# Attention values in larger groups of key tiles, with seven probability buffers

**Profile.** One profiled execution on the slowest core, in us unless ns is written; L12 is line 12 of the kernel. 1 busy time (PEld: TensorE's weight loads), 2 busy tenths in 40 slices (PEclk: granted clock), 3 DMA queues, 4 the chain that ended last, 5 costly groups with the idle time before them and its releaser, 6 DMA issues.

```text
span 537.0 us, 6566 instructions; the slowest of 8 cores (533.2 to 537.0 us)
## 1 busy us (share of the span) xinstructions
PE 527.5 (98%) x2325; PEld 329.2 (61%) x2325; DVE 368.3 (69%) x566; ACT 300.4 (56%) x519; POOL 257.9 (48%) x144
## 2 busy tenths in 40 slices
PE   6999999999999999999999899999999999999997
PEld 4478666556655666545788675755565566555466
DVE  4677727776777578858772864487678767874873
ACT  2563759456845775472155746765586558546410
POOL 3620390956197629480061009375908790957000
PEclk9899999999999999999999999999999999999999
DMA  8120010100010100021010001020001000000004
GB/s 225 51 80 0 2 39 11 49 1 20 16 45 5 54 21 0 11 89 41 0 40 0 1 0 39 1 62 0 21 0 60 0 21 2 19 0 21 0 1 156
DMA packets 8960, 16.18 MB, mean 30 GB/s; under 512 B 2144, under 2 KB 5216, under 8 KB 8928
## 3 DMA queue, kind: packets, MB, share of 16 engines
q1 hardware_dynamic: 8784, 15.50, 9.3%
q10 hardware_dynamic: 144, 0.26, 0.1%
HBM read 10.51 MB, written 2.10 MB: 23 GB/s over the span
## 4 chain that ended last, share of the span: by engine, by line
PE 95%; DVE 1%; DMA 1%; ACT 1%; issue 0%; POOL 0%; SPq 0%; POOLq 0%
PE bank L983 30%; PE bank L1170 22%; PE bank L1155 13%; PE bank L1052 12%; PE bank L1160 11%; PE bank L1014 3%; PE bank L1058 2%; DMA x_res<-x 1%; PE bank L1070 1%; DVE q_lm L748 0%; PE bank L1078 0%; PE bank L1064 0%; DVE stats L772 0%; ACT q_hh L623 0%; ACT k_h L623 0%; ACT k_lh L633 0%
## 5 line engine op out<-in xcount | busy, mean ns | idle before, releaser
L756 DVE TENSOR_REDUCE mx<-bank 128x1 f32<-128x512 f32 x256 | 163.7, 683 | 59.3 <-PE bank L1052 55.6
L692 ACT ACTIVATE probs<-bank 128x512 f32<-128x512 f32 x256 | 143.4, 598 | 88.3 <-PE bank L1160 81.9
L565 POOL TENSOR_TENSOR sum_pool<-sum_pool,probs 128x1024 f32<-128x1024 f32 x68 | 162.7, 2393 | 7.3 <-ACT probs L692 2.5
L1170 PE MATMUL bank<-probs,v_sb 128*64 128x512 f32 x512 | 124.4, 605 | 0.0
L565 POOL TENSOR_TENSOR sum_pool<-sum_dve,probs 128x1024 f32<-128x1024 f32 x14 | 33.2, 2371 | 178.7 <-ACT probs L692 165.6
L1155 PE MATMUL bank<-q_hh,k_lh 128*128 128x512 f32 x256 | 107.2, 419 | 0.0
L1160 PE MATMUL bank<-q_lm,k_h 65*128 65x512 f32 x256 | 101.6, 397 | 0.0
L1052 PE MATMUL bank<-k_lh,q_hh 128*128 128x512 f32 x256 | 82.4, 406 | 1.9 <-ACT q_hh L631 1.5
L1155 PEld LDWEIGHTS bank<-q_hh,k_lh 128*128 128x128 f32 x256 | 48.3, 189 | 40.7 <-issue 18.7
L1170 PEld LDWEIGHTS bank<-probs,v_sb 128*64 128x64 f32 x512 | 30.9, 136 | 57.7 <-issue 30.2
L1052 PEld LDWEIGHTS bank<-k_lh,q_hh 128*128 128x128 f32 x256 | 46.7, 190 | 25.0 <-DVE mx L756 11.4
(11 more groups left out here) (79 smaller groups left out, 594.9 us busy)
## 6 DMA issues: line engine op xcount, KB each, us to landing
w_stage<-weights SPq DMA_DIRECT2D x15, 512.0 KB, 3.5
recips<-dens SPq DMA_DIRECT2D x96, 32.0 KB, 1.8
y<-x_res SPq DMA_DIRECT2D x8, 256.0 KB, 2.2
x_res<-x SPq DMA_DIRECT2D x3, 512.0 KB, 10.4
sum_pool<-weights SPq DMA_DIRECT2D x1, 512.0 KB, 11.9
x_res<-x ACTq DMA_DIRECT2D x1, 256.0 KB, 5.0
x_res<-x SPq DMA_DIRECT2D x1, 256.0 KB, 4.8
par<-params SPq DMA_DIRECT2D x1, 28.0 KB, 7.0
```

Source lines behind the costliest of these rows:

```text
L565: gp.tensor_tensor(sum_pool[:, :], (sum_dve if first else sum_pool)[:, :], probs_of(layer, h, tile)[:, :], ALU.add).then_inc(adds_pool, 1)
L692: sc.activation(probs_of(layer, h, j)[:, half_of(n)], bank[SCORE_BANKS[g % 3]][:, :], ACT.Exp, scale=SCALE).then_inc(exps_done, 1)
L756: v.reduce_max(mx[:, t, n:n + 1], ps[:, :], axis=AX.X).then_inc(dve_drained, 1)
L1170: done = mm(o_ps[h % 2][rows_of(half), :], v_sb[:, j, h * D:(h + 1) * D], probs_of(layer, h, j)[:, half_of(half)], start=(j == 0), stop=(j ...
```

**Timings so far.**

| | before |
|---|---|
| time, median of 3 runs | 537.46 us (537.25 to 537.74) |
| the profiled execution's own time | 538.69 us |
| its span, slowest core | 537.0 us |
| TensorE busy (PE) | 527.5 us, 98% |
| VectorE busy (DVE) | 368.3 us, 69% |
| ScalarE busy (ACT) | 300.4 us, 56% |
| GpSimd busy (POOL) | 257.9 us, 48% |
| values matmuls (L1170) | 124.4 us busy, 512 of them |
| ScalarE's exponentials waiting for scores | 81.9 us in 94 waits |

**Task.**

```python
x_norm = group_norm(x, gamma, beta)                 # 512 channels, 1024 positions
q, k, v = split(project(x_norm))                    # 8 heads x 64
attn = softmax(q @ k.T / 8)                         # 1024 x 1024 a head
x = x + project_out(attn @ v)
```

**Patch.** The groups of key tiles whose values are taken together change: three, two and two tiles in an even head (steps 1, 3, 5), five and four in an odd one (steps 1 and 5), five, two, two and two in the last head. The slots of the other work (`EVEN_STEPS`, `ODD_STEPS`) stay. The ring of `probs` has seven buffers in place of five; the space comes from the outputs of pairs 1 and 2, which go to tiles that are free by then. For this the split of pair 1's output moves from step 7 of head 4 to steps 2 (high part) and 4 (low part) of head 5.

```diff
-PROBS = 5
+PROBS = 7
...
-VALUES_AT = [[], [2, 1]] * (JT // 2)
+EVEN_VALUES = [[], [4, 3, 2], [], [3, 2], [], [3, 2], [], []]
+ODD_VALUES = [[], [5, 4, 3, 2, 1], [], [], [], [4, 3, 2, 1], [], []]
+LAST_VALUES = [[], [5, 4, 3, 2, 1], [], [2, 1], [], [2, 1], [], [2, 1]]
...
-O_HIGH_AT = {(2, JT - 1): 0, (4, JT - 1): 1, (LAST, 0): 2}
-O_LOW_AT = {(2, JT - 1): 0, (4, JT - 1): 1, (LAST, 3): 2}
+O_HIGH_AT = {(2, JT - 1): 0, (5, 2): 1, (LAST, 0): 2}
+O_LOW_AT = {(2, JT - 1): 0, (5, 4): 1, (LAST, 3): 2}
...
-        o_hi01 = sb("o_hi01", [P, 2, T], F32R)
-        o_lo01 = sb("o_lo01", [P, 2, T], F32R)
+        o_hi0 = sb("o_hi0", [P, T], F32R)
+        o_lo0 = sb("o_lo0", [P, T], F32R)
...
-            return (o_hi01[:, pair, :], o_lo01[:, pair, :]) if pair < 2 else (h_hi[:, pair, :], h_lo[:, pair, :])
+            if pair == 2:
+                return q_hh[2][:, :], k_lh[2][:, :]
+            return (h_hi[:, 2 + pair // 2, :], h_lo[:, 2 + pair // 2, :]) if pair else (o_hi0[:, :], o_lo0[:, :])
...
-                        for back in VALUES_AT[j]:
+                        for back in (LAST_VALUES if h == LAST else ODD_VALUES if h % 2 else EVEN_VALUES)[j]:
                             if j >= back:
                                 values(layer, h, j - back)
                             elif h > 0:
```

**Predicted.** TensorE, busy through 98% of the span, was taken to set the time. 537.5 us, minus 7.7 for saved group edges, plus 18.5 for uncovered waits, gave 548 us, between 538 and 556.

**Effect.** The kernel now needs 4.7% more time.

The changed kernel takes 563.35 us (median of 4 runs, 562.52 to 564.31), the kernel before 537.6 us: a ratio of 1.047 with a 95% interval of 1.042 to 1.051. It is 25.7 us slower. Two runs further down had one die at a lower clock (625.48 us with the group at the end of odd heads put back, 581.43 us of the kernel before); the medians count them, the ratios and ranges do not.

The account below looks back on a forecast made before the run.

Parts of the forecast that it names:

- 22 group edges saved: 11 fewer values groups in a layer, 22 in all, at about 0.35 us a group: minus 7.7 us.
- 8 ends of even heads: Without the group there, TensorE waits for the bank ScalarE's first exponential frees: about 1.0 us in 8 heads.
- 6 ends of odd heads: Without the group there, the transpose of the maxima's row waits for VectorE: about 1.4 us in 6 heads.
- step 3 of odd heads: Second group of odd heads gone: ten maxima of 0.68 us meet 6 us of TensorE work, some 0.4 us in 6 heads.
- the split's low part: Low part of the second pair's output moves into a step full of maxima: about 1.5 us, twice.
- taken off for overlap: Added waits total plus 22 us at most; shares of them overlap, so 18 to 19 was taken.
- more buffers bring nothing: More probability buffers bring no gain, since TensorE doesn't wait for them in the kernel before; no size given.

**Why the prediction was wrong.**

The changed kernel took 563.35 us against 537.6, and 548 was forecast, 538 to 556 as the range. The direction was right, and so was the main mechanism: the values matmuls had covered TensorE's waits for VectorE and ScalarE, and taken from their places they uncovered them. The size was off, a rise of 25.7 us in place of 10.5, because one effect was missing, the clock that falls behind a stop, and because the waits were taken to overlap in part.

**Main cause.** TensorE is the bottleneck, and the change takes value groups out of steps in which TensorE would otherwise outrun the engines that it feeds, while all other work keeps its place. With the groups of before put back, and the seven buffers, the free tiles and the later split kept, the kernel took 540.58 us; so 23 of the 26 us need the new groups. With the new groups kept and only the split moved out of the way it took 553.7 us: about 16 of the 26 us are the plain waits at the heads' ends and at step 3, less the saved edges. The last 9.65 us come from the new groups and the split's new place together; beside the old groups that place costs only 1.8 us.

The forecast was a sum, and the table sets each of its terms beside what was measured, in us for both layers. An edge is what a group of values costs besides its tiles. At the end of an even head the next head's second score waits for ScalarE's exponential, at the end of an odd head the transposed maxima wait for VectorE, and at step 3 of an odd head a maxima's matmul waits for VectorE to free a bank. The low part is VectorE's half of the split of the second pair's output, now among the maxima of head 5.

| term | forecast | measured |
|---|---|---|
| 22 group edges saved | -7.7 | -6.4 (0.29 an edge) |
| 8 ends of even heads | +8 | +8.4 (0.94 and 0.11 of restart each) |
| 6 ends of odd heads | +8.4 | +9.6 (1.60 each) |
| step 3 of odd heads | +2.4 | +3.5 (0.59 each) |
| step 3 of head 0, twice | none | +1.1 |
| the split's low part | +3.0 | +4.8 (2.40 each) |
| stretches at half the clock | none | +5.6 (2.8 each) |
| taken off for overlap | -3.5 | none |

The measured terms add to 26.6 us, within 1 us of the difference. The edges are what is left when the 11.3 us of waits in a layer are set against the 8.1 us that a layer is longer with the split moved (by the heads' distances in the traces), so they are no check of the sum; but the two kernels with one end put back give nearly the same, 0.27 us (1.05 of wait, 0.78 gained) and 0.31 us (1.60 and 1.29). Why an edge is less than the 0.35 us forecast was not isolated.

- **The step that failed most: the clock was left out of the sum**, 5.6 us of the miss. Behind the stop of 2.47 us at step 4 of head 5 TensorE was granted 0.50 of its clock for 6.8 us on five of eight cores in each layer, which made that head 2.8 us longer again (40.9 against 38.13 us). The slowest core sets the time, so the worst case counts. With the split moved, stop and half clock were gone together, and the kernel was 9.65 us faster. The Trainium skill, page "TensorE: Matmul & The Clock Gate", section "What's actually happening", says that the clock has two levels, 2.4 GHz after activity and 1.2 GHz after idleness; the trace agrees with both levels (1.00 and 0.50). Stops of 1.83 us in other heads had no such stretch behind them. But a long stop is not the only way there: with both ends put back and the split early two of eight cores had 3.4 us at half the clock behind waits of 0.87, 0.37 and 0.37 us. What decides it is not shown.
- **The waits were let overlap**, "shares of it will overlap, so I take 18 to 19", 3.5 us of the miss. They lie in different steps, several microseconds apart, and each stood in full: putting back the group at even ends took away only its own wait (0.78 us a head end net), and left the gaps of 0.48 and 1.60 us as they were. The group at odd ends likewise (1.29 us net).
- **The split was sized too small**, 1.8 us of the miss. The forecast of 1.5 us is what two low parts of 0.75 us each take when nothing disturbs them. At their new place they took 0.96 and 1.75 us, since GpSimd was working on tiles of SBUF too: an addition that ended at 204.51 us, then the subtraction of weights (1.72 us each, 1.29 when left alone). Moved two steps earlier, where GpSimd was idle, the same two took 1.41 us together.
- The waits at the head ends were read rightly from the trace of before, to 0.2 us each; over 14 head ends that still made 1.6 us, and step 3 of odd heads was 1.1 us more than forecast. A stop costs 0.11 us more than its length, which was not counted, and the same wait at step 3 of head 0 (1.1 us) was not seen. The point that more buffers bring nothing held: with them and the old groups all heads but head 5 kept their length to 0.02 us.

**What to carry to other kernels.**

On the bottleneck engine, work that depends on nothing recent is a cover: before it is gathered into larger groups, list what the engines around it do while it runs, and move the waiting work along with it. Price each wait that comes to light in full; waits some microseconds apart don't overlap, and one stop of over 2 us on TensorE, at times a few shorter waits, can be followed by several microseconds at half the clock. Size an instruction that is moved by what runs beside it at the new place, not by its undisturbed duration.

**What the runs showed of the hardware.**

A group of n key tiles (8 matmuls for two) took 1.01, 1.87, 2.73, 3.58 and 4.44 us for n of 1 to 5, from its first start to that of the matmul behind it: 0.86 us a tile and 0.15 once. Long groups have no price of their own.

VectorE and GpSimd took turns where both read two tiles of SBUF. Low parts of 0.75 us took 0.96 and 1.75, GpSimd's subtractions of 1.29 us took 1.73 and 1.71. Each low part ended 0.55 us after an instruction of GpSimd (ends at 204.51 and 206.19), and each subtraction 1.12 or 1.13 us after a low part (ends at 205.06 and 206.74). In the kernel before, such a low part took from 0.74 to 2.73 us. The Trainium skill, page "SBUF — State Buffer", section "SBUF: two separate sides", says that the two share a pair of ports, held by one of them for a whole instruction; the ends in the trace agree (VectorE's second, at 204.98, ends at 206.74, 0.55 us after GpSimd's first, which ends at 206.19).

The same stop of 2.47 us was followed by 6.8, 3.4 or 0 us at half the clock, on cores of one chip in one execution: after the stop in the first layer core 1 had 6.8, core 3 had 3.4 and core 2 none. A stop of 1.01 us at the same place, with the old groups, had none on any core; yet two of eight cores had 3.4 us of it in head 5 with both ends put back and the split early, where no matmul started more than 0.87 us late.
